# A chain of four graph networks: bias rows, weight sums, edge weights, attention softmax and queue order rewritten

### Which function is being tuned?

```python
# network 0: three layers  x = relu(adj @ (x @ W) + b), the last without relu
# network 1: hypergraph convolution, relu, layer norm (gamma, beta), convolution with W2
h = relu(hypergraph_conv(x, adj, W1, b1))
h = layer_norm(h, gamma, beta)
y = hypergraph_conv(h, adj, W2, b2)          # plus x
# network 2: attention, softmax over the nodes of a graph
w = sum(scores * adj_matrix, axis=-1, keepdims=True)
w = softmax(w, axis=1);  out = w * v
# network 3: diffusion over K = 3 hops
e = leaky_relu(sj[:, None, :] + si[:, :, None] + ab[0], negative_slope=0.2)
alpha_matrix = A * exp(e)
transition = alpha_matrix / (sum(alpha_matrix, axis=-1, keepdims=True) + 1e-12)
H = sum over k of  Xk @ Wk[k] + bk[k],   Xk = transition @ Xk
out = relu(H)
```

### Which lines change?

The three long bias rows are loaded to one partition each over ScalarE's queue and spread over 128 partitions by matmuls with a row of ones; the three hop biases are summed by a three-row matmul. The sums of W2 weighted by gamma and beta come from matmuls with two columns, whose two result rows are written to DRAM and broadcast back. The edge weights are one leaky ReLU and one exponential in place of two exponentials and a maximum. The softmax of the attention keeps one column per graph: the scores are spread over all partitions by a transpose, the maximum, the exponential and the division work on columns, and the sum is a matmul with ones. All five plans and the order of the loads are new.

```diff
 PE_PLAN = {
...
-    "ax": (4.07, 8.31868, 15.896, 27.7661, 34.7, 45.7159, 53.5373, 68.3494),
...
-    "s2": (13.5436, 21.9663, 28.5191, 37.78, 51.1718, 59.58, 74.9369, 82.33),
...
-    "setup_w2_mean": 21.0569,
-    "setup_wa": 23.4279,
...
-    "hop2": (136.252, 153.724, 169.961, 177.14, 188.98, 202.1, 207.764, 207.881),
+    "setup_b1": 3.47,
+    "setup_bk": 4.33,
+    "setup_b3_b2": 4.77,
+    "ax": (5.63, 10.05, 11.29, 18.68, 24.62, 35.75, 39.43, 56.40),
...
+    "s2": (12.84, 20.95, 27.59, 32.78, 43.97, 53.59, 65.48, 83.49),
+    "setup_w2_sums": 15.65,
...
+    "setup_wa": 29.00,
...
+    "hop2": (147.59, 161.94, 174.44, 186.16, 194.69, 206.40, 210.72, 214.83),
...
 ACT_PLAN = {
...
-    "setup_hyp_w1T": 13.6394,
-    "setup_w_qkv": 16.0164,
-    "s2": (16.26, 23.06, 30.0813, 39.31, 51.5008, 62.2256, 73.8592, 88.473),
-    "setup_hops": 19.53,
...
-    "setup_w2c": 23.54,
...
-    "edge": (128.75, 145.99, 159.69, 170.87, 183.614, 196.32, 200.26, 203.38),
...
+    "s2": (14.45, 22.56, 29.20, 34.95, 47.47, 60.40, 71.84, 85.10),
...
+    "setup_hyp_w1T": 20.24,
...
+    "setup_w_qkv": 28.29,
...
+    "setup_w2c": 51.41,
...
+    "setup_hops": 69.42,
...
+    "edge": (139.25, 148.88, 162.14, 176.19, 189.13, 200.24, 205.25, 207.68),
...
 SP_PLAN = {
-    "load": (1.38, 1.39, 1.4, 1.41, 9.17, 10.4, 19.89, 39.41),
-    "store": (142.81, 164.12, 176.06, 182.43, 194.22, 208.49, 213.47, 215.48),
+    "load": (0.00, 0.01, 0.02, 0.03, 17.82, 25.93, 33.77, 49.62),
+    "setup_spread": 26.93,
+    "store": (174.09, 186.98, 197.92, 199.54, 209.97, 217.73, 218.83, 220.16),
 }
...
 
-        loads = (("w1",), ("vec_cols",), ("w2",), ("w3", "gcn_b3"), ("hyp_w2T",), ("hyp_w1T", "hyp_b1", "hyp_b2"), ("w_qkv",),
-                 ("w_hop0", "w_hop1", "dif_wvT", "dif_bk", "dif_ab"))
+        loads = (("w1",), ("vec_cols",), ("w2",), ("w3",), ("gcn_b3", "hyp_b2"), ("hyp_b1",), ("dif_bk",), ("dif_ab",), ("hyp_w1T",),
+                 ("hyp_w2T",), ("w_qkv",), ("w_hop0", "w_hop1"), ("dif_wvT",))
         loaded_sem = {group: sem(group[0] + "_in") for group in loads}
...
+            def spread_w2():
+
+                sp.wait_ge(w2_rows_sb, 1)
+                sp.dma_start(w2_rows_dram[:], w2_rows[:]).then_inc(w2_stored, 16)
+                sp.wait_ge(w2_stored, 16)
+                sp.dma_start(w2_mean[:], w2_rows_dram[0, :].partition_broadcast(P)).then_inc(w2_spread, 16)
+                sp.dma_start(hyp_shift[:], w2_rows_dram[1, :].partition_broadcast(P)).then_inc(w2_spread, 16)
 
 
             load(0)
-            for n in ("w1", "vec_cols", "w2"):
+            load_const("w1")
+            load_const("vec_cols")
+            load_const("w2")
+            load(1)
+            load_const("w3")
+            load(2)
+            load_const("hyp_w1T")
+            load_const("hyp_w2T")
+            load(3)
+            for n in ("w_qkv", "w_hop0", "w_hop1", "dif_wvT"):
                 load_const(n)
-            load(1)
-            for n in loads[3]:
-                load_const(n)
-            load(2)
-            for n in loads[4] + loads[5]:
-                load_const(n)
-            load(3)
-            for n in loads[6] + loads[7]:
-                load_const(n)
+            sp.dma_start(ab_col[:], weights["dif_ab"].partition_broadcast(P)).then_inc(const_in["dif_ab"][0], 16)
             for name, p in in_order(SP_PLAN):
                 if name == "store":
                     store(p)
+                elif name == "setup_spread":
+                    spread_w2()
...
-            def w2_mean(_):
-
-
-                bank = take("setup_w2_mean", None)
-                pe.wait_ge(consts_set, 3)
-                pe.wait_ge(beta_in, HC)
-                pe.wait_ge(w2_added, HC - 1)
-                mm(bank[:], mean_rows[:], flat(w2_sums), start=True, stop=True).then_inc(w2_averaged, 1)
+            def spread(dst, n, start=True, stop=True):
+
+                return mm(dst, ones[0:1, :], rows[0:1, n], start=start, stop=stop)
+
+            def b3_b2(_):
+                bank = take("setup_b3_b2", None)
+                pe.wait_ge(ones_set, 1)
+                pe.wait_ge(*const_in["gcn_b3"])
+                spread(bank[:, 0:F], row_at["gcn_b3"])
+                spread(bank[:, F:2 * F], row_at["hyp_b2"]).then_inc(b3_b2_ps, 1)
+
+            def b1(_):
+                bank = take("setup_b1", None)
+                pe.wait_ge(ones_set, 1)
+                pe.wait_ge(*const_in["hyp_b1"])
+                spread(bank[:, 0:DH], row_at["hyp_b1"]).then_inc(b1_ps, 1)
+
+            def bk(_):
+
+                bank = take("setup_bk", None)
+                pe.wait_ge(ones_set, 1)
+                pe.wait_ge(*const_in["dif_bk"])
+                mm(bank[:, 0:F], ones[0:HOPS, :], bk_rows[:], start=True, stop=True).then_inc(bk_ps, 1)
+
+            def w2_sums(_):
+
+
+                bank = take("setup_w2_sums", None)
+                pe.wait_ge(*const_in["hyp_w2T"])
+                pe.wait_ge(gamma_beta_set, 2)
+                for h in range(HC):
+                    last = mm(bank[0:2, 0:F], gamma_beta[:, h, :], hyp_w2T[:, h, :], start=(h == 0), stop=(h == HC - 1))
+                last.then_inc(w2_summed, 1)
 
             def wa(_):
 
                 bank = take("setup_wa", None)
                 pe.wait_ge(*const_in["vec_cols"])
                 pe.wait_ge(*const_in["dif_wvT"])
+                pe.wait_ge(ones_set, 1)
+                pe.wait_ge(bv_scaled, 2)
                 for c in range(FC):
                     for o in range(FC):
                         mm(bank[:, 2 * c:2 * c + 2], dif_wvT[:, o, c * P:(c + 1) * P], aw_cols[:, :, o],
                            start=(o == 0), stop=(o == FC - 1))
-                for o in range(FC):
-                    last = mm(bank[:, 8:10], bv_col[:, o:o + 1].to_broadcast([P, P]), aw_cols[:, :, o],
-                              start=(o == 0), stop=(o == FC - 1))
-                last.then_inc(wa_ps, 1)
+                mm(bank[:, 8:9], ones[:], bv_aw_sum[:], start=True, stop=True).then_inc(wa_ps, 1)
 
 
...
             def score_row(p):
+
                 bank = take("score", p)
                 after(pe, scored, p)
-                mm(bank[0:G, 0:N], score[p][:], ident[:], start=True, stop=True).then_inc(score_ps.sem, 1)
-
-            def prob_col(p):
+                for g in range(G):
+                    last = turn(bank[:, g * N:(g + 1) * N], score[p][:, g:g + 1].to_broadcast([P, P]), ident[:])
+                last.then_inc(score_ps.sem, 1)
+
+            def prob_sum(p):
+
                 bank = take("prob", p)
-                after(pe, prob_normed, p)
-                mm(bank[:, 0:G], prob_row[p][:], ident[0:G, 0:G], start=True, stop=True).then_inc(prob_ps.sem, 1)
+                after(pe, prob_exp, p)
+                mm(bank[:, 0:G], ones[:], prob_e[p][:], start=True, stop=True).then_inc(prob_sum_ps.sem, 1)
 
...
         def _(act):
+            for n, at in row_at.items():
+                act.dma_start(rows[0:1, at], weights[n].unsqueeze(0)).then_inc(const_in[n][0], 16)
+            act.dma_start(bk_rows[:], weights["dif_bk"].rearrange("(k n) -> k n", k=HOPS)).then_inc(const_in["dif_bk"][0], 16)
+
...
             def exp(p):
                 after(act, max_found, p)
-                after(act, prob_normed, prob_e.before(p))
-                nc.scalar.activation(prob_e[p][:], bank_of("score", p)[0:G, 0:N], ACT.Exp, bias=neg_max[p][:],
-                                     accum_out=prob_sum[p][:]).then_inc(prob_exp.sem, 1)
+                after(act, prob_sb, prob_e.before(p))
+                for g in range(G):
+                    nc.scalar.activation(prob_e[p][:, g:g + 1], score[p][:, g:g + 1], ACT.Exp,
+                                         bias=neg_max[p][:, g:g + 1]).then_inc(prob_exp.sem, 1)
 
             def x3T_hi_(p):
...
             def edge(p):
 
                 after(act, s_row_ps, p)
                 after(act, s_col_made, p)
-                after(act, s_col02_made, p)
-                after(act, alpha_made, e_pos.before(p))
-                for g in range(G):
-                    row = bank_of("s_row", p)[:, g * N:(g + 1) * N]
-                    nc.scalar.activation(e_pos[p][:, g, :], row, ACT.Exp,
-                                         bias=s_col[p][:, g:g + 1]).then_inc(edge_exp.sem, 1)
-                    nc.scalar.activation(e_neg[p][:, g, :], row, ACT.Exp, scale=0.2,
-                                         bias=s_col02[p][:, g:g + 1]).then_inc(edge_exp.sem, 1)
+                after(act, alpha_made, e_exp.before(p))
+                for g in range(G):
+                    nc.scalar.activation(leaky[p][:, g, :], bank_of("s_row", p)[:, g * N:(g + 1) * N], ACT.Prelu,
+                                         bias=s_col[p][:, g:g + 1], alpha=0.2).then_inc(edge_leaky.sem, 1)
+                after(act, edge_leaky, p)
+                nc.scalar.activation(flat(e_exp[p]), flat(leaky[p]), ACT.Exp).then_inc(edge_exp.sem, 1)
 
...
 
 
```

(160 more changed lines are left out.)

186 lines of the change are left out of this document (75 added, 111 removed), and 139 rows, old and new, of tables (ACT_PLAN, DVE_PLAN, PE_PLAN, POOL_PLAN).

### What does the profiler show before the change?

One profiled execution on the slowest core, in us unless ns is written; L12 is line 12 of the kernel. 1 busy time (PEld: TensorE's weight loads), 2 busy tenths in 40 slices (PEclk: granted clock), 3 DMA queues, 4 the chain that ended last, 5 costly groups with the idle time before them and its releaser, 6 DMA issues.

```text
span 254.1 us, 4883 instructions; the slowest of 8 cores (249.2 to 254.1 us)
## 1 busy us (share of the span) xinstructions
PE 226.6 (89%) x1460; PEld 203.7 (80%) x1460; DVE 191.4 (75%) x627; ACT 144.5 (57%) x315; POOL 111.8 (44%) x153
## 2 busy tenths in 40 slices
PE   6556499989999999999999999999999999799960
PEld 5456488989899999999989977888797888578740
DVE  1685669795856658869979949987986988865883
ACT  2521386676756657762837745547537674557632
POOL 2470066367744763461437226144472253414343
PEclk9999859999999999999999999999999999989995
DMA  4999940002000000000000000001001010001003
GB/s 122 258 151 154 275 139 0 1 3 63 0 3 1 3 0 3 1 0 4 0 0 3 0 1 3 0 4 41 3 3 41 0 43 29 15 0 44 3 5 119
DMA packets 8713, 9.75 MB, mean 38 GB/s; under 512 B 880, under 2 KB 7280, under 8 KB 8688
## 3 DMA queue, kind: packets, MB, share of 16 engines
q1 hardware_dynamic: 8688, 9.45, 15.0%
HBM read 7.35 MB, written 2.10 MB: 37 GB/s over the span
## 4 chain that ended last, share of the span: by engine, by line
PE 66%; DVE 12%; DMA 7%; issue 5%; SPq 4%; ACT 4%; DVEq 0%; POOLq 0%; ACTq 0%; POOL 0%
PE bank L531 16%; PE bank L532 14%; PE bank L533 14%; DMA w_qkv_raw<-in_w_qkv 7%; PE bank L546 5%; PE bank L735 3%; PE bank L539 3%; PE bank L668 3%; SPq L487 2%; PE bank L653 2%; PE bank L729 2%; DVE ln_stats L970 2%; DVE x L1139 1%; PE bank L686 1%; PE bank L692 1%
## 5 line engine op out<-in xcount | busy, mean ns | idle before, releaser
L1298 POOL TENSOR_TENSOR ln_rstd<-ln_var_eps,neg_half 128x2 f32<-128x2 f32 x32 | 22.9, 716 | 53.8 <-DVE ln_var_eps L980 53.3
L784 ACT ACTIVATE x<-x,ln_shift,ln_rstd 128x256 f32<-128x256 f32 x48 | 26.2, 597 | 8.4 <-POOL ln_shift L1302 8.3
L531 PE MATMUL bank<-w2c_hi,hT_hi 128*128 128x256 f32 x64 | 18.6, 291 | 0.0
L970 DVE BATCH_NORM_STATS2 ln_stats<-x 128x6 f32<-128x256 f32 x48 | 17.8, 412 | 0.1
L532 PE MATMUL bank<-w2c_lo,hT_hi 128*128 128x256 f32 x64 | 17.9, 279 | 0.0
L533 PE MATMUL bank<-w2c_hi,hT_lo 128*128 128x256 f32 x64 | 17.8, 279 | 0.0
L838 ACT ACTIVATE h_act<-h_act 128x512 f32<-128x512 f32 x16 | 10.1, 631 | 13.3 <-DVE h_act L1072 13.1
L760 ACT ACTIVATE y<-bank 128x512 f32<-128x512 f32 x16 | 9.6, 597 | 12.9 <-PE bank L533 12.9
L1072 DVE SCALAR_TENSOR_TENSOR h_act<-bank,deg_inv,hyp_b_row 128x512 f32<-128x512 f32 x16 | 11.8, 746 | 5.9 <-PE bank L533 3.4
L1324 POOL TENSOR_TENSOR y<-y,bk_sum 128x512 f32<-128x512 f32 x8 | 10.3, 1282 | 10.3 <-ACT y L760 10.3
L531 PE MATMUL bank<-w_hop_hi,x3T_hi 128*128 128x512 f32 x32 | 14.7, 459 | 0.0
(11 more groups left out here) (182 smaller groups left out, 846.6 us busy)
## 6 DMA issues: line engine op xcount, KB each, us to landing
x_in<-in_x SPq DMA_DIRECT2D x8, 256.0 KB, 7.1
out<-y SPq DMA_DIRECT2D x8, 256.0 KB, 2.2
adjT<-in_adjT SPq DMA_DIRECT2D x8, 128.0 KB, 5.1
x<-in_w SPq DMA_DIRECT2D x3, 256.0 KB, 5.6
qkv<-in_w_hop SPq DMA_DIRECT2D x2, 384.0 KB, 13.5
y<-in_hyp_w2T SPq DMA_DIRECT2D x1, 512.0 KB, 11.2
h_act<-in_hyp_w1T SPq DMA_DIRECT2D x1, 512.0 KB, 11.6
w_qkv_raw<-in_w_qkv SPq DMA_DIRECT2D x1, 384.0 KB, 18.5
```

The source lines that it names most:

```text
L531: mm(dst, lhsT[0], rhs[0], start=start, stop=False)
L784: nc.scalar.activation(buf[p][:, g, :], buf[p][:, g, :], ACT.Identity, bias=shift[n][p][:, g:g + 1], scale=rstd[n][p][:, g:g + 1]).then_in ...
L970: v.bn_stats(stats[n][p][:, g, :], src).then_inc(stated[n].sem, 1)
L1298: gp.tensor_tensor(rstd[n][p][:], var_eps[n][p][:], neg_half[:], ALU.pow).then_inc(rooted[n].sem, 1)
```

### How long did it take before?

| quantity | before |
|---|---|
| time, median of 3 runs | 254.05 us (253.44 to 254.52) |
| span of the profiled execution | 254.1 us |
| spans of the eight cores | 249.2 to 254.1 us |
| TensorE matmul busy | 226.6 us (89%) x1460 |
| VectorE busy | 191.4 us (75%) x627 |
| ScalarE busy | 144.5 us (57%) x315 |
| GpSimd busy | 111.8 us (44%) x153 |
| DMA moved | 9.75 MB, 8713 packets |
| chain that ended last | PE 66%, DVE 12%, DMA 7%, issue 5% |

### Did it help?

New time over old: 0.9433, so faster.

The changed kernel took 239.75 us (median of 4 runs, 239.33 to 240.03), the kernel before 253.81 us on the same chip (253.44 to 254.52): a ratio of 0.9433 with a 95% interval of 0.9409 to 0.9458, 14.1 us less. (Ratios here leave out executions in which one die ran at a lower clock or which took over 1.5% longer than the fastest of their kernel, and so do times unless a median of all runs is named.) The profiled execution's slowest core had a span of 238.0 us against 254.1.

What follows compares the result with a forecast made beforehand. TensorE was taken to bound the kernel wherever it has data, except at the start, held by the transfer queue. Of 16.7 us there 8 to 9 come back, perhaps 1 more at the end: 254.05 - 9 = 245 us, range 237 to 251.

Steps and rivals of the forecast that it cites:

- edges and softmax "are off the path" in the dense stretch: Dense stretch, 80 to 120 us: leaky ReLU, single exponential and column softmax relieve VectorE, change TensorE's work by little.
- shorter chains at the end: End of the kernel: shorter chains give back perhaps 1 us more.
- The cause given for the start: First 40 us: transfer queue delays attention weights to 30.2 us; ScalarE's order puts their split ahead of the s2 copy.
- The size of the start: First 40 us: of 16.7 us (13.9 idle, 2.8 low clock) about 8 stay, 8 to 9 come back.
- The row matmuls: Start: 1280 columns spreading the bias rows cost at most 4.3 us of TensorE, in time in which it is idle.
- The rival: Dense stretch: new orders stall TensorE 2 us for each of eight pairs, less 9 gained, 261 us; chance of slower 0.08.
- the second stretch: From 30 to 40 us: granted clock 0.66, 8.28 us of work instead of about 5.5, 2.8 us more.

### Why was the prediction right in its number and only in part in its reasons?

The time fell by 14.1 us, to 239.75. The prediction was 245, in a range of 237 to 251, so the number held, though the gain was over half as large again as the 9 us forecast; several steps behind it did not hold.

**Main cause.** The new edge weights and the column softmax, together with an order that is made for them. With the two exponentials, the maximum and the row softmax put back into the changed kernel, and nothing else, it took 250.02 us: 10.3 of the 14.1 us are gone (10.0 by the ratios to the kernel before on each chip). But the same operations put alone into the kernel before gained only 3.6 us. So the operations alone are worth 3.6 us, all the rest without them 4.6 us (254.67 on that chip to 250.02), and both together 14.1: 5.9 us come only from having both. In the new order the second matmul of a pair's softmax stands 1.7 to 2.9 us behind the first for six of the eight pairs, where it was 3.3 to 6.7 us before; with the old row form TensorE waited there six times, 2.6 us in all, for the scaled row, and with the new form not at all. Second comes the transfer queue: with only the broadcasts of the bias rows put back the changed kernel took 244.44 us, 4.7 more. With operations and broadcasts both put back, so that only the new order and the W2 sums by matmul remain, the median of ten runs was 254.73 us against 254.59 before: these two by themselves gain nothing, or at most 2.2 us by the four fastest runs.

**The step that failed: edges and softmax "are off the path" in the dense stretch.** The prediction read this from a TensorE that was busy for all 40.00 us from 80 to 120 us. That stretch holds none of these operations: in the kernel before the first matmul of a softmax starts at 129.1 us and the first exponential of an edge at 153.6 us. Nor does the busy time show it: a matmul of 256 columns is recorded as 0.28 us long and the next starts 0.12 us later, so a TensorE that loses time in every step is still shown as busy. Counted by steps (from the start of each matmul to the next; what goes beyond the usual step of its kind is lost), the old operations in the new kernel lose 17.7 us from 140 us on, the new ones 10.0. From 160 to 200 us TensorE ran 264 matmuls instead of 243. Between 40 and 140 us, where two of the eight pairs reach the softmax and none the edges, the two differ by little: 12.0 against 11.4 us lost. The prediction allowed 1 us for shorter chains at the end; against the kernel before, the whole change lost 6.4 us less from 140 us on, and 1.3 us less before the first and after the last matmul.

**The cause given for the start: half right.** That transfers bound the start was right. With the broadcasts back, the queue moved 127 GB/s from 10 to 20 us at a share of 1.00, against 266 GB/s at 0.82 without them, and TensorE waited 6.7 us for W2. That ScalarE's early split of the attention weights by itself holds the copies was wrong. Moved later in the kernel before, together with the two other early splits, it gave 255.2 us, no gain: VectorE then stood 5.1 us at the incidence matrix of a pair that had not landed. Moved early in the changed kernel, it gave 239.92 us, no loss. A chain of waits names the entry that waited last; it does not say that the next entry is ready.

**The size of the start: somewhat too small, and mostly given back.** The prediction gave back 8 to 9 us of 16.7 at the start. By steps (on the slowest core) 16.0 us less were lost up to 40 us and 4.5 us of work were added over the whole kernel, 11.5 us net. But a faster start alone is not that much time at the end: the kernel with the old operations has the same start (6.3 us lost up to 40 us instead of 22.2) and is only 4.6 us faster than before, since by steps it loses 3.6 us more between 40 and 140 us, 1.3 us more from then on and does 6.7 us more work. That the total fell into the range is thus partly luck: one term was missing, and another was worth less by itself than it looked.

**The row matmuls: a little dearer than the bound, and not in idle time.** The prediction bounded the matmuls that spread the bias rows at 4.3 us of TensorE, in time in which it is idle anyway. In TensorE's groups of the kernel after (count, busy us, mean ns, idle time before) they are busy for 2.0, 1.9 and 1.1 us, 5.0 in all.

```profile
L583 PE MATMUL bank<-rows,ones 1*128 1x512 f32 x2 | 2.0, 1118 | 1.9 <-DMA rows<-in_hyp_b 1.9
L583 PE MATMUL bank<-rows,ones 1*128 1x256 f32 x4 | 1.9, 626 | 0.0
...
L603 PE MATMUL bank<-bk_rows,ones 3*128 3x256 f32 x2 | 1.1, 626 | 0.0
```

And they stand ahead of the first pair. TensorE's timeline of the kernel after, and under it the first pair in the kernel before (start us, length us):

```profile
5.09 2.04 PE L583 MATMUL bank<-rows,ones 1*128 1x512 f32 x2 [1.92 <-DMA rows<-in_hyp_b]
...
9.62 2.08 PE L565 MATMUL bank<-adjT,x_in 128*128 128x128 f32 x8
```

```profile
4.07 2.08 PE L546 MATMUL bank<-adjT,x_in 128*128 128x128 f32 x8 [0.89 <-DMA x_in<-in_x]
```

On the eight cores the first pair starts at 8.4 to 9.7 us instead of 4.0 to 6.0. What that delay costs at the end was not measured by itself.

**The rival, 261 us by new stalls in the dense stretch,** did not come: the longest wait of TensorE in the kernel after is 2.6 us, once. The fear was not idle, though. Two orders of the kernel before made by hand, with splits, edge preparation and W2 sums later, took 267.56 us and about 261.7 us, by waits of up to 5.4 us for a GpSimd tile.

**What stays open.** Which entries of the five lists, beyond the splits, hold the start of the kernel before was not isolated, as every order made by hand brought a wait of its own. That the old operations cost more in the new order than in the old one is shown by the time lost ahead of the four matmuls that use softmax and edge weights (11.1 us against 5.7, about half of the difference ahead of the softmax's second matmul); that this is because the order leaves less time there is argued from the distances between the matmuls, not tried by itself. The price of the W2 sums by matmul was not measured by itself; the trace shows them busy for 1.9 us, and 1.7 us, at the lower clock, for the mean matmul that they replace.

### What carries over to other kernels?

Before calling a chain of the other engines off TensorE's path, look at a stretch in which that chain runs; and where TensorE is shown as busy all the time, count its matmuls in equal windows, or the steps from start to start. A shorter chain and the order of the engines' lists belong together: the same operations were worth 3.6 us in the old order and 10.3 us in the one made for them. Seven kilobytes of bias rows spread over 128 partitions by the transfer itself (896 KB) cost 4.7 us of this kernel's time behind a full queue; matmuls with a row of ones did the same for 5.0 us of TensorE at the very start, and held the first pair up by about 4 us.

### What did the runs show of the hardware that was not expected?

**The granted clock at the start is not in the rows until it first changes.** The windows of the kernel after show 1.00 up to 20 us, but its matmuls there step at the lower level:

```profile
13.55 0.42 PE L551 MATMUL bank<-axT_lo,w_hi 128*128 128x256 f32 x1
13.77 0.41 PE L552 MATMUL bank<-axT_hi,w_lo 128*128 128x256 f32 x1
```

The step is 0.22 us for 256 columns. Matmuls of 256 columns step by the same 0.21 us at 35.5 us in the kernel before, in the window whose granted clock is 0.66, and by 0.12 us at 28 us in the kernel after. So these are the two levels, 1.2 and 2.4 GHz. By the steps and the trace's first record of the clock the lower level lasted until 19.3 us in the kernel after and until 26.7 us in the kernel before, which fell to it once more from 30.1 to 37.0 us. The prediction counted only the second stretch.

**Leaky ReLU and exponential in turn needed one table load.** ScalarE's groups of the kernel after:

```profile
L948 ACT ACTIVATE leaky<-bank,s_col 128x128 f32<-128x128 f32 x16 | 5.0, 363 | 4.1 <-issue 1.5 <-DVE s_col L1201 1.4 <-PE bank L763 1.2
...
L951 ACT ACTIVATE e_exp<-leaky 128x256 f32<-128x256 f32 x8 | 3.3, 418 | 0.3
...
L811 ACT ACT_TABLE_LOAD x1 | 1.3, 1283 | 2.3 <-issue 2.3
```

They alternate for eight pairs with a single table load of 1283 ns. The Trainium skill's page "ScalarE: Activation LUTs" (section "Table sets: the hidden batching unit") says that tables come as sets and that a load is paid when the set changes; the single load here agrees.

**A weight of 2 columns was no cheaper than a full one.** The matmul that makes the score's row, with a weight of 128*2, stepped by 0.155 us per record in the kernels with the old softmax; with weights of 128*128 and the same 128 columns the usual step was 0.11 us. In the timeline of the old softmax above, the weight load behind it came after 0.22 us of idle time that no engine caused ("issue").
